# Attention scores moved from TensorE to VectorE, routing weights to GpSimd, one addition held back

### What does this kernel compute?

```python
# two convolution gates on x first
t = _to_tokens(x)                                   # (32, 256, 64)
t = t + _L2_attn_ref(_ln_t(t), ...)
t = t + _L2_ffn_ref(_ln_t(t), ...)
t = t + _L3_attn_ref(_ln_t(t), ...)
t = t + _L3_ffn_ref(_ln_t(t), ...)

def _L2_attn_ref(x, Wp, bp, Wg):                    # A = 32, window 16
    proj = tanh(einsum('btd,ad->bta', x, Wp) + bp)
    g = sigmoid(einsum('bta,oa->bto', proj, Wg))    # one score per token
    return windowed_sum(g * x) / windowed_sum(g)

def _L3_attn_ref(H, fc_w, fc_b, score_w):           # D = 64, causal over the first axis
    Q = tanh(einsum('tnd,ed->tne', H, fc_w) + fc_b)
    e = einsum('tne,e->tn', Q, score_w)             # one score per token
    return causal_attend(H, e)                      # online softmax

def _L2_ffn_ref(x, Wg, bg, W1, b1, W2, b2):         # 8 experts, 2 chosen; _L3_ffn_ref is alike
    top_w, top_i = top_k(x @ Wg + bg, 2)
    w_dense = sum(one_hot(top_i) * softmax(top_w))  # routing weights
    for e in range(8):
        out += w_dense[:, e] * (gelu(x @ W1[e] + b1[e]) @ W2[e] + b2[e])
```

### What was edited?

- The attention projection is computed with tokens in the rows of the result: four matmuls, each with 128 tokens as the weights and both halves of the projection weights (32 or 64 columns each) as the moving side, in place of two matmuls of 512 columns. VectorE adds the two halves and the bias (`project_sum`, two operations on 128x128 for L2, 128x256 for L3), ScalarE applies Tanh to that tile, and VectorE multiplies by the score weights and sums along the row (`score`). The eight recorded TensorE matmuls of the score go.
- The six small operations that make the routing weights go from VectorE to GpSimd, between the first addition of the slot and the power of the variance.
- GpSimd's last addition of the slot (`add(main, 2)`) waits until VectorE has applied the next slot's first normalisation.
- ScalarE's Tanh of the projection comes half a step later (p = 2 in place of the end of p = 1), and the score weights come with the scalars in place of an input of their own.

```diff
@@ -61,14 +61,18 @@
 
 V0, VCW, VHC, VPOOL, NVEC = 0, 2 * K0, 2 * K0 + 2 * K1, 2 * K0 + 4 * K1, 2 * K0 + 4 * K1 + 3
 
-S_B0, S_CW, S_HC, S_HW, S_BG, NSCAL = 0, 1, 5, 9, 13, 13 + 2 * NE
+S_B0, S_CW, S_HC, S_HW, S_BG, S_ATT = 0, 1, 5, 9, 13, 13 + 2 * NE
+ATT_N = {"l2": A_DIM, "l3": D}
+S_BIAS = {"l2": S_ATT, "l3": S_ATT + 2 * A_DIM}
+NSCAL = S_ATT + 2 * A_DIM + 2 * D
 
 
 NORM_PRE, NORM_V = 8 + 5, 8 + 6 + 8
-PREP_V = 2 + 14 + 2 + 4
-PREP_D, PREP_L = 2 + 14, 2 + 2
-L2_V, L2_WX = 2 + 8 + 1 + 3, 2 + 8 + 1
-L3_V, L3_ARG = 2 + 6 + 5 + 5 + 4 + 2, 2 + 6
+NORM_APPLIED = 8 + 6 + 4
+PREP_V, PREP_P = 2 + 14, 2 + 4
+PREP_L = 2 + 2
+L2_V, L2_WX = 2 + 4 + 8 + 1 + 3, 2 + 4 + 8 + 1
+L3_V, L3_ARG = 2 + 4 + 6 + 5 + 5 + 4 + 2, 2 + 4 + 6
 
 
 class Steps:
...
@@ -175,15 +178,16 @@
 
         wx = in_x(NT, D + 1)
         wtmp = in_x(NT, D)
-        tn, pj = {"l2": in_gxn(NT, D)}, {"l2": in_gxn(BT)}
+        tn, pj = {"l2": in_gxn(NT, D)}, {"l2": in_gxn(NT, A_DIM)}
         tn.update({c: in_gxn(NT, D) for c in ("f0", "l3", "f1")})
-        pj["l3"] = in_gxn(BT)
+        pj["l3"] = in_gxn(NT, D)
         ts = {c: sb(f"ts_{c}", [P, BT], F32R) for c in every}
         rt = [in_x(9, NT, NE) for f in range(2)]
         rs = [sb(f"rs_{f}", [P, 9, NT]) for f in range(2)]
         rw = [sb(f"rw_{f}", [P, NT, D], F32R) for f in range(2)]
         rT = [sb(f"rT_{f}", [P, BT], F32R) for f in range(2)]
         wg = sb("wg", [P, 9, NT])
+        sco = {c: sb(f"sco_{c}", [P, NT]) for c in ("l2", "l3")}
         se = sb("se", [P, 4, NJ])
         sx = sb("sx", [P, 4, 4, NJ])
         run_max = sb("run_max", [P, NJ, 2])
...
@@ -466,12 +474,35 @@
                     pool.wait_ge(norm_v[s], norms(s, k2) * NORM_V + NORM_PRE)
                     pool.tensor_tensor(nrs[s][:, lo:hi], nsm[s][:, lo:hi, 5], mhalf[:, lo:hi], ALU.pow).then_inc(norm_p[s], 1)
 
+                def route_weights():
+
+                    if prep is None:
+                        return
+                    a, t, w = rt[1 - f], rs[1 - f], rw[1 - f]
+                    rp = Steps(pool, cp[mixture], prep * PREP_P)
+                    pool.wait_ge(cv[mixture], (prep + 1) * PREP_V)
+                    rp.did(pool.tensor_tensor(a[:, BOTH], a[:, ONE], a[:, TWO], ALU.add))
+                    rp.did(pool.tensor_tensor(a[:, TURN], a[:, TWO], a[:, ONE], ALU.subtract))
+                    pool.wait_ge(ca[mixture], prep * 5 + 3)
+                    rp.wait()
+                    rp.did(pool.tensor_tensor(a[:, TURN], a[:, TURN], bc(t[:, TH, :].unsqueeze(2), [P, NT, NE]), ALU.mult))
+                    rp.wait()
+                    rp.did(pool.tensor_tensor(a[:, WSUM], a[:, BOTH], a[:, TURN], ALU.add))
+                    rp.did(pool.tensor_tensor(w[:, :, 0:NE], a[:, BOTH], a[:, TURN], ALU.add))
+                    rp.wait()
+                    rp.did(pool.tensor_tensor(w[:, :, NE:2 * NE], a[:, WSUM], w[:, :, 0:NE], ALU.subtract))
+                    assert rp.n == PREP_P
+
                 if fin is not None:
                     add(own_slot(1 - f, fin), NP - 1)
                 if main is not None:
                     add(main, 1)
+                route_weights()
                 power()
                 if main is not None:
+                    if next_att is not None:
+                        s, k2 = after(slot, k)
+                        pool.wait_ge(norm_v[s], norms(s, k2) * NORM_V + NORM_APPLIED)
                     add(main, 2)
 
             pipeline(pool, slots)
...
@@ -587,11 +618,8 @@
                 def att_project():
                     if att is None:
                         return
-                    act.wait_ge(ct[layer], att * (3 if layer == "l3" else 4) + 2)
-                    if layer == "l3":
-                        act.activation(pj["l3"][:], mps["l"], ACT.Tanh, bias=col[:, 1:2]).then_inc(ca["l3"], 1)
-                    else:
-                        act.activation(pj["l2"][:], mps["l"], ACT.Tanh, bias=col[:, 3:4]).then_inc(ca["l2"], 1)
+                    act.wait_ge(cv[layer], att * (L3_V if layer == "l3" else L2_V) + 4)
+                    act.activation(pj[layer][:], pj[layer][:], ACT.Tanh).then_inc(ca[layer], 1)
 
                 def att_exponent():
                     if att is None:
...
@@ -600,13 +628,13 @@
                         act.wait_ge(cv["l3"], att * L3_V + L3_ARG)
                         act.activation(sx[:, 0, :, :], se[:], ACT.Tanh, scale=0.5).then_inc(ca["l3"], 1)
                     else:
-                        act.wait_ge(ct["l2"], att * 4 + 3)
-                        act.activation(wg[:, 0, :], mps["l"][:, 0:NT], ACT.Tanh, scale=0.125).then_inc(ca["l2"], 1)
+                        act.wait_ge(cv["l2"], att * L2_V + 6)
+                        act.activation(wg[:, 0, :], sco["l2"][:], ACT.Tanh, scale=0.125).then_inc(ca["l2"], 1)
 
                 def prep_exponent():
                     if prep is None:
                         return
-                    act.wait_ge(cv[mixture], prep * PREP_V + PREP_D)
+                    act.wait_ge(cv[mixture], (prep + 1) * PREP_V)
                     act.activation(rs[e_prep][:, 5, :], rs[e_prep][:, 4, :], ACT.Tanh, scale=0.5).then_inc(ca[mixture], 1)
 
                 def turned():
...
@@ -621,10 +649,12 @@
                 for p in range(NP):
                     gelu(2 * p, 0)
                     if p == 1:
-                        stack(layer, att, 4 if slot == "B" else 3, "l")
+                        stack(layer, att, 3 if slot == "B" else 2, "l")
                     gelu(2 * p, 1)
                     if p == 1:
                         stack(mixture, prep, 3, "f")
+                    elif p == 2:
+                        att_project()
                     elif p == 3:
                         if slot == "A":
                             att_exponent()
...
@@ -634,9 +664,7 @@
                     if p == 0:
                         turned()
                     gelu(2 * p + 1, 1)
-                    if p == 1:
-                        att_project()
-                    elif p == 2:
+                    if p == 2:
                         if slot == "B":
                             att_exponent()
                     elif p == 3:
...
@@ -863,17 +891,10 @@
                         return
                     pe.wait_ge(cv[layer], att * (L3_V if layer == "l3" else L2_V) + 2)
                     at = FC_COL if layer == "l3" else WP_COL
-                    two_pass(mps["l"], (wsh[:, at:at + P], wsl[:, at:at + P]), (ts[layer][:], ts[layer][:])).then_inc(ct[layer], 1)
-
-                def score():
-
-                    if att is None:
-                        return
-                    pe.wait_ge(ca[layer], att * 4 + 3)
-                    at = 0 if layer == "l3" else 2
+                    n = ATT_N[layer]
                     for q in range(NT):
-                        m = pe.matmul(mps["l"][:, q:q + 1], pj[layer][:, q * P:(q + 1) * P], col[:, at:at + 1],
-                                      start=True, stop=True)
+                        m = pe.matmul(mps["l"][:, q * 2 * n:(q + 1) * 2 * n].rearrange("p (r a) -> p r a", r=2),
+                                      ts[layer][:, q * P:(q + 1) * P], wsx[:, :, at:at + n], start=True, stop=True)
                     m.then_inc(ct[layer], 1)
 
                 def windows():
...
@@ -903,7 +924,7 @@
 
                     if main is None:
                         return
-                    pe.wait_ge(cv[own_f], blk * PREP_V + PREP_V)
+                    pe.wait_ge(cp[own_f], (blk + 1) * PREP_P)
                     if ended is not None:
 
                         if slot == "A":
...
@@ -925,7 +946,6 @@
                         turn(mixture, prep, "f")
                     elif p == 2:
                         route()
-                        score()
                     second(spread, p)
                     mm1(2 * p + 1)
                     if p == 0:
...
@@ -1263,6 +1279,8 @@
                     if prep is None:
                         return
                     dve.wait_ge(ct[mixture], prep * 3 + 2)
+                    if not (isinstance(prep, int) and prep == 0):
+                        dve.wait_ge(cp[mixture], prep * PREP_P)
                     bias = bc(sc[:, S_BG + f2 * NE:S_BG + (f2 + 1) * NE].unsqueeze(1), [P, NT, NE])
                     parts = mps["f"][:, 0:2 * NT * NE].rearrange("p (q r e) -> p q r e", r=2, e=NE)
                     pr.did(dve.tensor_tensor(rt[f2][:, L], parts[:, :, 0, :], bias, ALU.add))
...
@@ -1285,27 +1303,32 @@
                         return
                     t = rs[f2]
                     pr.did(dve.tensor_tensor(t[:, DIFF, :], t[:, M2, :], t[:, M1, :], ALU.subtract))
-                    assert pr.n == PREP_D
-                    a = rt[f2]
-                    pr.wait(PREP_D - 1)
-                    pr.did(dve.tensor_tensor(a[:, BOTH], a[:, ONE], a[:, TWO], ALU.add))
-                    pr.did(dve.tensor_tensor(a[:, TURN], a[:, TWO], a[:, ONE], ALU.subtract))
-
```

(94 more changed lines are left out.)

### What did one profiled run look like?

The page is one execution under the profiler, slowest core; times in us unless marked ns, Lnnn a source line. Parts: engine busy times, 40 slices in busy tenths (PEclk is TensorE's granted clock), DMA queues, the critical chain, the costliest instruction groups (busy, mean ns, idle before and its releaser), DMA issues.

```text
span 849.3 us, 14179 instructions
## 1 busy us (share of the span) xinstructions
PE 747.3 (88%) x3458; PEld 453.6 (53%) x3458; DVE 643.5 (76%) x2388; ACT 505.9 (60%) x979; POOL 225.9 (27%) x170
## 2 busy tenths in 40 slices
PE   3469714888899999999999999999999999999776
PEld 3468503654555555555555555555555555554443
DVE  6588578486787878788888888888888787876651
ACT  0022002536477777777777777777777777777544
POOL 4453050032022222222232222223222222233021
PEclk9769855779699999999999999999999999999889
DMA  8900000000000000000000000000000000000000
GB/s 186 211 0 1 1 0 1 1 0 1 0 2 1 8 1 7 0 6 0 7 0 6 6 0 6 0 6 0 6 0 6 0 6 0 7 1 6 7 7 7
DMA packets 10384, 10.88 MB, mean 13 GB/s; under 512 B 6576, under 2 KB 9136, under 8 KB 10160
## 3 DMA queue, kind: packets, MB, share of 16 engines
q1 hardware_dynamic: 9984, 9.63, 4.8%
q10 hardware_dynamic: 368, 0.87, 0.4%
HBM read 8.40 MB, written 2.10 MB: 12 GB/s over the span
## 4 chain that ended last, share of the span: by engine, by line
PE 59%; DVE 32%; issue 5%; ACT 1%; DVEq 1%; DMA 1%; POOL 0%; POOLq 0%; ACTq 0%
PE ps L817 20%; PE ps L775 13%; PE ps L776 10%; DVE gxn L1210 5%; PE ps L808 2%; PE ps L682 2%; PE ps L875 2%; DVE nst_B L1180 2%; DVE X L1161 2%; DVE ts_l L1223 2%; PE ps L898 1%; DVE X L1005 1%; DVE X L1121 1%; PE ps L858 1%; PE ps L836 1%
## 5 line engine op out<-in xcount | busy, mean ns | idle before, releaser
L554 ACT ACTIVATE xn<-ps,b1s 128x512 f32<-128x512 f32 x512 | 330.7, 688 | 119.2 <-PE ps L776 115.3
L817 PE MATMUL ps<-xn,w 128*64 128x512 f32 x1024 | 247.9, 605 | 2.6 <-DVE X L1161 2.6
L775 PE MATMUL ps<-ts_f,wsx 128*128 128x512 f32 x512 | 221.2, 432 | 1.3 <-ACT T L540 0.7
L776 PE MATMUL ps<-ts_f,wsx 128*128 128x512 f32 x512 | 207.2, 405 | 0.0
L775 PEld LDWEIGHTS ps<-ts_f,wsx 128*128 128x128 f32 x512 | 99.8, 195 | 103.3 <-ACT xn L554 47.0
L1161 DVE SCALAR_TENSOR_TENSOR X<-ps,b2s,X 128x512 f32<-128x512 f32 x128 | 95.9, 749 | 77.1 <-PE ps L817 71.5
L458 POOL TENSOR_TENSOR gxn<-X 128x512 f32<-128x512 f32 x32 | 41.3, 1290 | 353.9 <-DVE X L1161 353.9
L817 PEld LDWEIGHTS ps<-xn,w 128*64 128x64 f32 x1024 | 62.5, 136 | 111.1 <-issue 92.1
L458 POOL TENSOR_TENSOR gxn<-gxn,X 128x512 f32<-128x512 f32 x64 | 83.2, 1300 | 127.7 <-DVE X L1161 127.7
L776 PEld LDWEIGHTS ps<-ts_f,wsx 128*128 128x128 f32 x512 | 99.9, 195 | 17.8
L562 ACT ACTIVATE X<-ps 128x512 f32<-128x512 f32 x128 | 76.4, 597 | 26.0 <-PE ps L808 25.3
(11 more groups left out here) (222 smaller groups left out, 983.9 us busy)
## 6 DMA issues: line engine op xcount, KB each, us to landing
wsf<-ws SPq DMA_DIRECT2D x2, 1092.0 KB, 13.9
X<-x SPq DMA_DIRECT2D x4, 512.0 KB, 7.7
out<-gxn SPq DMA_DIRECT2D x16, 128.0 KB, 1.7
bands<-taps SPq DMA_DIRECT2D x2, 496.0 KB, 9.8
mix<-sel_img ACTq DMA_DIRECT2D x1, 512.0 KB, 5.3
w<-w2a SPq DMA_DIRECT2D x1, 512.0 KB, 16.2
w<-w2b SPq DMA_DIRECT2D x1, 512.0 KB, 15.9
mhw<-hw_rows SPq DMA_DIRECT2D x16, 32.0 KB, 9.5
```

What stands on the lines that cost most here:

```text
L554: act.activation(hid[:, e // 2 % 2, e % 2, c, :], hps[e % 2][:, c, :], ACT.Gelu, bias=b1s[:, f, 2 * e + c:2 * e + c + 1]).then_inc(gelu_do ...
L775: pe.matmul(dst, weights[0], tokens[0], start=True, stop=False)
L776: return pe.matmul(dst, weights[1], tokens[1], start=False, stop=True)
L817: m = pe.matmul(yps[h * D:(h + 1) * D, :], w2[ff][:, 2 * p + h, c, :], hid[:, p % 2, h, c, :], start=(c == 0), stop=(c == NC2 - 1))
```

### How fast was the old version?

| | PE | DVE | ACT | POOL | PE clock |
|---|---|---|---|---|---|
| busy us, whole span | 747.3 | 643.5 | 505.9 | 225.9 | 0.92 |
| busy us, 0 to 175 | 103.96 | 119.79 | 37.77 | 53.49 | 0.73 |
| busy us, 175 to 300 | 112.46 | 98.55 | 76.75 | 27.62 | 0.90 |
| busy us, 300 to 700 | 398.98 | 332.03 | 299.56 | 110.88 | 1.00 |
| busy us, 700 to 849 | 131.86 | 93.15 | 91.88 | 33.91 | 0.95 |

### What did the forecast say?

The prediction took TensorE to bound the kernel, with VectorE close behind. TensorE's relief of 1.05 us less 0.2 us for GpSimd's order and VectorE's closer chain, times 32 slots, gave 27 us less: 825 us, range 810 to 842 us.

### What happened to the run time?

The kernel now needs 1.4% more time.

The changed kernel takes 863.28 us (median of 4 runs, 861.89 to 865.16) against 851.9 us before: the ratio is 1.0135, with a 95% interval of 1.011 to 1.016. It is slower by 1.35%, where a faster kernel, 825 us, had been forecast. The profiled execution took 862.11 us, its span is 860.3 us.

A forecast was written before the change was run, and what follows sets the result against it.

The forecast's parts named there:

- TensorE gives up 0.9 to 1.2 us a slot, all of it on the path: TensorE, each slot: the score's 0.89 us goes, the projection's 0.74 us becomes 0.45 to 0.75; 29 to 38 us in all.
- VectorE stays at about 18 us of work and gaps, under TensorE's 19, so TensorE sets the slot: VectorE, each slot: loses 1.1 us, gains 1.1 to 1.7, on average 0.3 more; stays below TensorE's about 19.
- The held addition frees 0.3 us: GpSimd's last addition, moved from beside the first four normalisations to beside the other four: only 0.3 us counted back.
- GpSimd's new order costs 0.2 us: GpSimd, six operations ahead of the power the next normalisation needs, and VectorE's closer chain: 0.2 us a slot lost.
- the forecast's strongest rival: Six small GpSimd operations at 1.27 us each, normalisation some 5 us late: 882 us; chance of slower by over 0.5% 0.09.
- The sum, 825 us: Whole kernel: 32 slots times (1.05 - 0.2) us, 27 us less, so 825 us.

### Why was the prediction wrong?

The main cause of the slower kernel is that the length of a slot is no longer set by TensorE but by a ring through VectorE: it normalises tokens, TensorE makes the logits from them, VectorE routes, scales and prepares the next normalisation. The change lengthened two stretches of this ring, by 0.41 us (the score) and 0.32 us (GpSimd's longer queue), and shortened the third by only 0.27 us. VectorE's slot, cut at M (end of the second expert scaling), N (first normalisation of the next blocks) and R (start of the routing, which waits for TensorE's logits), mean of the two kinds of slot, in us:

| kernel | M to N | N to R | R to M | sum | ratio to before |
|---|---|---|---|---|---|
| before | 4.71 | 9.90 | 5.63 | 20.24 | 1 |
| changed | 5.03 | 9.63 | 6.04 | 20.70 | 1.0135 |
| weights and hold changed, projection and score left on TensorE | 5.05 | 9.98 | 5.42 | 20.45 | 1.000 |
| power ahead of the weights on GpSimd | 4.02 | 10.74 | 6.03 | 20.79 | 1.015 |
| weights ahead of the first addition | 4.69 | 9.63 | 6.03 | 20.35 | 1.005 |
| held addition cut to 4 of 512 columns | 5.03 | 9.23 (8.87 where nothing else collides) | 6.04 | 20.30 | 0.992 |
| both of the last two together | 4.69 | 9.03 | 6.03 | 19.75 | 0.9865 |

The sum is the slot of one profiled execution, within some hundredths; the ratio is from the medians of all executions, so the two don't match row by row. The kernel with the weights ahead was profiled at 850.79 us, its fastest, with a median of 859.88. The one with the cut addition was profiled at 849.55 us; it has slots as long as before in the stretch shown, and is shorter in the slots ahead of it. The change adds 0.41 us where the score now stands (R to M), 0.32 us where GpSimd's queue ends (M to N), and takes off only 0.27 us where TensorE had been waited for (N to R): 0.46 us x 32 slots = 15 us, with 11 us measured.

The steps of the forecast stand in bold below, each with what was measured.

**TensorE gives up 0.9 to 1.2 us a slot, all of it on the path.** TensorE did get lighter, but that all of it would shorten the slot was false. Its recorded busy time fell from 20.2 to 19.6 us a slot (378 of 400 us, with 1.15 us idle a slot), and where they are on the chain of waits in the variants run here, the four projection matmuls add 0.62 to 0.66 us, where the two of before added 0.74. Of this the changed kernel shows 0.27 us, in N to R. N to R shrank from 9.90 to 8.87 us, 1.03 us, once GpSimd's held addition was almost left out; how much of this is TensorE's relief stays open, as the kernel before has an addition beside its first normalisations too and wasn't run without it. In the changed kernel the held addition takes 0.76 us of the 1.03: it makes four normalisations 1.78 us long in place of 0.98, and in every second slot a small product 1.25 us in place of 0.15.

**VectorE stays at about 18 us of work and gaps, under TensorE's 19, so TensorE sets the slot.** This is the step that failed: the slot took 20.7 us with both engines idle for a part of it. A sum over the slot was compared with a sum over the slot, and the waits between them were left out. VectorE is busy 17.3 us a slot in place of 16.8, waits 1.0 us for GpSimd's power, which it never did before, and still waits for TensorE by about 1.0 us, as the logits can't come before tokens that it normalised too late itself. In the list of waits of the kernel before, VectorE's waits for TensorE and ScalarE (18.8 + 12.2 + 5.0 + 4.9 us in 400, 2.1 us a slot) looked like slack to be filled. They sat in N to R; the score was put in R to M, where the kernel before had no such wait, and so it counts: its two operations are 0.84 us for L3 and 0.57 us for L2, less the 0.37 us of two routing operations that had left the same stretch. The kernel in which weights and hold are changed but not the score has 5.42 us there, the changed kernel 6.04.

**The held addition frees 0.3 us.** It frees nothing that the time shows: without the hold the changed kernel takes 1.0125 of before, with it 1.0135. The hold only moved the collision: with it the addition meets the second normalisations or the running sums, without it the first. A later place wasn't tried, though behind the third scaling of every second slot, as from 437 to 442 us, VectorE mostly reads TensorE's results or waits, and GpSimd is idle for 9.9 us behind its next addition. By the Trainium skill, page "SBUF — State Buffer", section "SBUF: two separate sides", the two engines share one pair of ports by an exclusive lock, which a VectorE operation with two inputs in SBUF needs as well, and the operation that starts first holds it to its end. The trace agrees for this collision: a product on 2 columns lasted 1.25 us beside an addition of 1.29 us that began 0.05 us before it. Elsewhere in this case the order of the recorded starts doesn't tell the winner; the rows are in the last section.

**GpSimd's new order costs 0.2 us.** The six small operations are cheap, 0.24 to 0.28 us each, so the forecast's strongest rival, in which each costs 1.27 us (882 us for the kernel), was far off. But the price was set by their place and not by their sum: addition, weights and power are 4.8 us without a pause, and VectorE needs the power 1.1 us earlier. M to N grew by 0.32 us although 0.8 us of routing weights had left it. With the weights moved ahead of the slot's first addition this came down to 4.69 us and the ratio to 1.005, 0.8% less. With the power ahead of the weights nothing was won (1.015), as TensorE's matmuls then waited 15.2 us in 400 for the weights.

**The sum, 825 us.** With the weights moved ahead and the held addition almost left out, the kernel took 841.18 us against 854.45 us, a ratio of 0.9865. It is faster than before, but it also leaves out work that the kernel before does. The rest of the way to 825 us would be about the 0.41 us of the score, 13 us by 32 slots, as an estimate that no run shows: TensorE is busy for 389.94 of 400 us in that kernel, 19.3 us of a slot of 19.8, and could stop the gain sooner. A run with most of the score left out did shorten R to M to 5.67 us, but the time only by some 4 us with overlapping intervals, since the shifted instructions met another addition of GpSimd and TensorE's clock fell in three slots. With routing weights and last addition changed but score and projection left on TensorE, the kernel was as fast as before (1.000, 0.997 to 1.004): the kernel is slow only together with the first part, projection and score, and where GpSimd's work stands decides by how much.

**What stays open.** With the first part alone, projection and score, the kernel took 883.23 us against 854.78 us. VectorE stopped behind nine jumps of its loop, 22.9 us in all, with instruction packets beside them (44 in 400 us, 3 in the changed kernel), so the part's own cost without them wasn't measured. Nor was the kernel before run with its addition cut.

### What carries over to other kernels?

Before work is moved to the engine that is second in line, mark where in the period its waits sit: only work put into a stretch that ends in a wait can be free. Here the two operations that add up the projection, 0.84 us for L3, stand ahead of such a wait, and that stretch still shrank; the 0.84 us of the score stand behind it and lengthened theirs. For an operation that is put into a queue, read what stands behind it there and who waits for that. A GpSimd addition that runs beside VectorE work can cost VectorE nearly its whole length (1.1 of 1.29 us here), so moving one in time is only of use if VectorE has a stretch of work there that isn't slowed by it, or waits anyway.

### What did the runs show of the hardware?

- GpSimd's small operations on 128x32 take 0.24 to 0.28 us, but its power on 128x8 takes 1.65 us, and 1.83 to 1.92 us when it runs beside VectorE's product of 128x256 on data in SBUF.
- Two operations that want the same port can end either way although their recorded starts stand in the same order. VectorE's second update of the numerators began 0.05 us before GpSimd's addition in two kernels; in one it took 0.28 us and the addition 1.37, in the other it took 1.41 us and the addition 1.28. The 1.1 us between them lengthen the slot, and an edit elsewhere can tip it.

The kernel with routing weights and hold changed and the score on TensorE, where VectorE isn't held up (0.28 us):

```profile
455.83 0.28 DVE L1418 SCALAR_TENSOR_TENSOR run_num<-run_num,sx,X 128x64 f32<-128x64 f32 x1
455.88 1.37 POOL L464 TENSOR_TENSOR gxn<-gxn,X 128x512 f32<-128x512 f32 x1 [2.14 <-DVE X L1190]
```

The changed kernel with its held addition almost left out, where VectorE waits (1.41 us):

```profile
451.16 1.41 DVE L1434 SCALAR_TENSOR_TENSOR run_num<-run_num,sx,X 128x64 f32<-128x64 f32 x1
451.21 1.28 POOL L467 TENSOR_TENSOR gxn<-gxn,X 128x512 f32<-128x512 f32 x1 [2.13 <-DVE X L1182]
```

- With both the score and the routing weights in VectorE's loop, VectorE stopped for 2.4 to 2.7 us behind the loop's jump in 8 rounds from 300 to 700 us, and the queues moved 44 packets of instructions in these 400 us in place of 3.
